# Loads of the experts' weights and the block plan moved between the last attention batch and the expert stage

## The edit

SyncE issues the weight pieces two at a time, with a wait for the two before, and all ten pieces and five biases before the expert stage, where the kernel before issued pieces 8 and 9 and biases 2 to 4 inside that stage. The load of `bo2b` comes at block 24 instead of block 11. On VectorE the block plan follows the ranks directly; the split of `v` comes behind the plan's steps and the gates behind the tables. On TensorE the two matmuls of the tables use bank 6 and come ahead of the whole `forward`; 24 idle matmuls stand in front of them, and 4 behind the transform instead of 26.

```diff
--- before.py
+++ after.py
@@ -800,21 +800,28 @@
             load_convolution()
             sp.wait_ge(S["pv"], NG * B)
             load_experts(sp, 0)
-            sp.wait_ge(e_in[0], 16)
             load_experts(sp, 1)
             sp.wait_ge(e_in[0], 32)
+            load_experts(sp, 2)
+            load_experts(sp, 3)
             store(B - 1)
-            load_experts(sp, 2)
-            sp.wait_ge(e_in[1], 16)
-            load_experts(sp, 3)
+            sp.wait_ge(e_in[1], 32)
+            load_experts(sp, 4)
+            load_experts(sp, 5)
             store_T(B - 1)
             sp.wait_ge(S["x1_out"], 16 * B)
             sp.wait_ge(S["ln2_done"], NT * B)
             load_biases(sp, 0)
-            for n in range(4, EARLY_PIECES):
-                sp.wait_ge(e_in[(n - 1) // CC], 16 * ((n - 1) % CC + 1))
-                load_experts(sp, n)
             load_biases(sp, 1)
+            sp.wait_ge(e_in[2], 32)
+            load_experts(sp, 6)
+            load_experts(sp, 7)
+            load_biases(sp, 2)
+            sp.wait_ge(e_in[3], 32)
+            load_experts(sp, 8)
+            load_experts(sp, 9)
+            load_biases(sp, 3)
+            load_biases(sp, 4)
             sp.wait_ge(S["xn2T_out"], 16 * B)
             sp.wait_ge(S["spare_clear"], 16)
             sp.wait_ge(U["wo_in"], 16)
@@ -1219,6 +1226,11 @@
                     idle_pair(idle16, P, halves=False)
                     idle_pair(idle16, P, halves=False)
 
+            def idle_full(count):
+
+                for n in range(count):
+                    pe.matmul(PS[:, 7, :], Fwd[:, HI, 0, 0:P], Fwd[:, HI, 0, :], start=True, stop=True)
+
             clock_up()
             pe.wait_ge(ident_in, 16)
             transposed_x(0)
@@ -1241,18 +1253,14 @@
             transposes(pe, 0)
             counts(B - 1, 3)
             pe.wait_ge(S["counts_in"], B)
-            pe.wait_ge(U["v2_lo"], 1)
-            pe.wait_ge(U["vx_sb"], 4)
-            for part in range(3):
-                transform_part(pe, v2, part, part // 2, part % 2, U["vf_ps"])
+            idle_full(24)
             pe.wait_ge(r_pool, 1)
             pe.wait_ge(r_dve, PLAN_STEPS)
             for n in range(2):
-                last = pe.matmul(PS[:, 4, 128 * n:128 * n + NBLK], ones[:, :], spread[:, n, :], start=True, stop=True)
+                last = pe.matmul(PS[:, 6, 128 * n:128 * n + NBLK], ones[:, :], spread[:, n, :], start=True, stop=True)
             last.then_inc(r_ps, 1)
-            transform_part(pe, v2, 3, 1, 1, U["vf_ps"])
-            for n in range(26):
-                pe.matmul(PS[:, 7, :], Fwd[:, HI, 0, 0:P], Fwd[:, HI, 0, :], start=True, stop=True)
+            forward(pe, 0)
+            idle_full(4)
 
         def attention_scalar(act):
             def split_x(b):
@@ -1799,10 +1807,12 @@
                                          op0=ALU.mult, op1=ALU.subtract)
                 assert tables + 2 == made[0]
                 assert tables == PLAN_STEPS
+                split_v_low(dve, 0)
                 dve.wait_ge(r_ps, 1)
-                dve.tensor_scalar(block_expert[:, :], PS[:, 4, 0:NBLK], float(NE - 1), None, ALU.min
+                dve.tensor_scalar(block_expert[:, :], PS[:, 6, 0:NBLK], float(NE - 1), None, ALU.min
                                   ).then_inc(r_tab, 1)
-                dve.tensor_copy(block_row[:, :], PS[:, 4, 128:128 + NBLK]).then_inc(r_tab, 1)
+                dve.tensor_copy(block_row[:, :], PS[:, 6, 128:128 + NBLK]).then_inc(r_tab, 1)
+                route_gates(B - 1)
 
             def clear_queries(g):
                 dve.memset(f(qs[:, GH * g:GH * g + GH, :]), 0.0).then_inc(q_zero, 1)
@@ -1844,8 +1854,6 @@
                 route_choice(B - 1, part)
             for part in range(2):
                 ranks(dve, B - 1, 3, part)
-            split_v_low(dve, 0)
-            route_gates(B - 1)
             block_tables()
 
         def attention_gpsimd(pool):
@@ -2027,17 +2035,8 @@
                 for u in range(RING):
                     n = RING * i + u
                     load_block(sp, n, rows[u], after=n - AHEAD + 1)
-                    if n == AHEAD - 1:
-                        load_biases(sp, 2)
+                    if n == 2 * AHEAD:
                         sp.dma_start(bo2b[:, :], bo2.partition_broadcast(P)).then_inc(U["wo_in"], 16)
-                    if n == AHEAD:
-                        load_biases(sp, 3)
-                    if n == AHEAD + 1:
-                        load_experts(sp, 8)
-                    if n == AHEAD + 2:
-                        load_experts(sp, 9)
-                    if n == AHEAD + 3:
-                        load_biases(sp, 4)
             sp.wait_ge(U["wo_in"], 32)
 
         def experts_tensor(pe):
```

## What the kernel has to compute

```python
x = x + attention(layernorm(x)) * silu(mlp(layernorm(x)))
xn = layernorm(x)
s = long_convolution(xn)                      # batches of 512 tokens, by a transform of 512 points
h = gelu(xn @ wg1 + bg1)
probs = softmax((h @ wg2 + bg2)[:, :20])
top_vals, top_idx = top_k(probs, 2)
gates = zeros(N, 20).at[arange(N)[:, None], top_idx].set(top_vals)
for e in range(20):                           # We[e] is 256 x 256, be[e] has 256 values
    y = y + gates[:, e:e + 1] * (xn @ We[e] + be[e])
x = x + s * silu(y)
```

## The kernel as it stood

| | |
|---|---|
| time, median of 3 runs | 1005.51 us (997.64 to 1015.99) |
| profiled execution, its own time | 1000.02 us |
| its span in the profile | 998.3 us |
| TensorE busy in the span | 931.3 us (93%) |
| VectorE busy | 688.3 us (69%) |
| ScalarE busy | 467.5 us (47%) |
| GpSimd busy | 359.9 us (36%) |
| mean granted clock of TensorE | 0.982 of full speed |

### One profiled run, no edit

The page is one execution under the profiler, slowest core; times in us unless marked ns, Lnnn a source line. Parts: engine busy times, 40 slices in busy tenths (PEclk is TensorE's granted clock), DMA queues, the critical chain, the costliest instruction groups (busy, mean ns, idle before and its releaser), DMA issues.

```text
span 998.3 us, 18482 instructions
## 1 busy us (share of the span) xinstructions
PE 931.3 (93%) x5870; PEld 717.9 (72%) x5870; DVE 688.3 (69%) x1475; ACT 467.5 (47%) x871; POOL 359.9 (36%) x605
## 2 busy tenths in 40 slices
PE   8789999999999999999999999986798998999996
PEld 5666876775776776686686676675677887788885
DVE  6475577677677577667667556656376438899998
ACT  4446555555546536636635644543232334444441
POOL 5214313713613622532451452353000034855550
PEclk9899999999999999999999999998899999999999
DMA  7946846544644634734624542067877652444431
GB/s 277 126 143 85 180 149 89 128 148 66 128 169 66 118 137 92 118 121 107 96 91 146 85 119 65 3 221 235 276 253 233 212 185 95 129 140 144 140 110 52
DMA packets 88184, 136.66 MB, mean 137 GB/s; under 512 B 9987, under 2 KB 63939, under 8 KB 86084
## 3 DMA queue, kind: packets, MB, share of 16 engines
q1 hardware_dynamic: 69348, 100.49, 41.1%
q10 hardware_dynamic: 12640, 18.75, 5.5%
q0 software_dynamic: 6144, 16.79, 5.3%
HBM read 79.36 MB, written 55.57 MB: 135 GB/s over the span
## 4 chain that ended last, share of the span: by engine, by line
PE 30%; issue 29%; POOL 17%; DVE 11%; DMA 5%; ACT 2%; SPq 1%; POOLq 0%; DVEq 0%; ACTq 0%
PE PS L2065 7%; POOL PT L1875 6%; PE PS L1080 4%; POOL slots_in L665 4%; PE PS L1066 4%; PE PS L829 3%; POOL h L1858 3%; PE PS L1038 3%; DVE tmp L481 3%; DMA Wes<-We 2%; PE PS L317 2%; PE PS L373 2%; POOL yg L2294 2%; PE PS L2051 2%; POOL idle_p L1869 2%
## 5 line engine op out<-in xcount | busy, mean ns | idle before, releaser
L1584 DVE TENSOR_REDUCE Mneg<-PS 128x2 f32<-128x1024 f32 (+2 forms) x192 | 194.9, 1043 | 60.4 <-PE PS L1042 59.2
L1332 ACT ACTIVATE PT<-PS 128x512 f32<-128x512 f32 (+1 forms) x384 | 172.4, 530 | 111.6 <-PE PS L1066 109.7
L1869 POOL TENSOR_TENSOR idle_p<-neghalf 128x1 f32<-128x1 f32 x128 | 24.7, 193 | 302.5 <-ACT PT L1332 302.5
L1038 PE MATMUL PS<-ks,qs 96*128 96x256 f32 (+3 forms) x512 | 118.0, 339 | 3.2 <-issue 2.1
L1066 PE MATMUL PS<-qs,ks 96*128 96x512 f32 (+3 forms) x512 | 118.5, 349 | 2.7 <-ACT PT L1332 1.5
L2294 POOL DMA_INDIRECT yg<-slots_out,pos x64 | 93.4, 1459 | 64.6 <-DVE tmq L514 46.8
L1066 PEld LDWEIGHTS PS<-qs,ks 96*128 96x128 f32 x512 | 85.4, 188 | 37.5 <-ACT PT L1332 19.1
L829 PE MATMUL PS<-xnT,Wgu 128*128 128x512 f32 x384 | 103.3, 410 | 5.8 <-DVE h L1520 5.8
L1875 POOL TENSOR_SCALAR_AFFINE_SELECT PT<-PT 128x256 f32<-128x256 f32 x256 | 99.0, 410 | 0.0
L829 PEld LDWEIGHTS PS<-xnT,Wgu 128*128 128x128 f32 x384 | 69.9, 191 | 28.9 <-DVE h L1520 9.2
L1080 PE MATMUL PS<-PT,V 128*32 128x512 f32 (+3 forms) x1024 | 85.5, 440 | 4.3 <-POOL PT L1875 3.3
(11 more groups left out here) (243 smaller groups left out, 1603.5 us busy)
## 6 DMA issues: line engine op xcount, KB each, us to landing
qs<-qk_parts SPq DMA_DIRECT2D x96, 128.0 KB
ks<-qk_parts SPq DMA_DIRECT2D x96, 128.0 KB
slots_out<-yb ACTq DMA_DIRECT2D x28, 384.0 KB, 3.2
xb<-slots_in SPq DMA_DIRECT2D x81, 128.0 KB, 2.9
qk_parts<-qhl SPq DMA_DIRECT2D x16, 512.0 KB, 2.7
qk_parts<-khl SPq DMA_DIRECT2D x16, 512.0 KB, 3.1
xn2T_parts<-xn2T SPq DMA_DIRECT2D x8, 1024.0 KB, 4.9
xT<-xn2T_parts ACTq DMA_DIRECT2D x7, 1024.0 KB
```

The costliest lines, as they stand in the source:

```text
L1038: pe.matmul(out, qs[:, hd, P * qt:P * qt + P], ks[:, hd, 0:keys], start=n % a_bank == 0, stop=False, skip_group_check=True)
L1332: act.activation(PT[:, g % 2, j, 512 * n:512 * n + width], PS[:, 4 + n, 0:width], ACT.Exp, scale=SCALE).then_inc(S["exped"], 1)
L1584: dve.tensor_reduce(out=Mneg[:, 0, qt, heads[0]:heads[-1] + 1], in_=all_of, op=ALU.max, axis=AX.X, negate=True).then_inc(S["maxed"], 1)
```

## Measured

The kernel needs nearly the same time, 0.45% less.

| | before | changed |
|---|---|---|
| time, median | 1005.62 us (997.64 to 1018.17, 20 runs) | 1000.40 us (995.87 to 1015.41, 20 runs) |
| ratio | | 0.9955, 95% interval 0.9935 to 0.9975 |
| span of the profiled execution | 998.3 us | 994.6 us |
| TensorE busy | 931.3 us | 931.1 us |

The ratio is worth 4.5 us of 1005.6 (2.5 to 6.5 us by the interval). TensorE is busy for the same time; what changed is where it waits, and at which clock its matmuls run.

The account below looks back on a forecast made before the run. The scatter, then the first blocks' loads, bound the expert stage's start; afterwards TensorE sets the pace, except for one hole. Terms -6.2 + 2 = -4 us took 1005.5 to 1001 us, range 993 to 1010.

Parts of the forecast that it names:

- The hole goes: Expert stage, blocks 12 to 14: TensorE's 4.5 us wait and 2 x 0.85 us of slow matmuls go, 6.2 us gained.
- The stage's start is set by the scatter of the last tokens: Expert stage's start: bounded by GpSimd's unchanged scatter, and behind it the first blocks' loads; no size given.
- The late transform: Before the expert stage: transform ends near 699 us, ScalarE's blocks 3 to 5 go out 4 to 5 us later; 2 us charged.
- the forecast's faster loads of a free queue: Expert stage's start: with some slack, they absorb part of the late loads' four to five microseconds; no separate size.
- The other way that was named: Expert stage's start: TensorE idles twice, blocks 3 to 5 come 5 us late, clock falls; 8 us lost, 1008 us, within 2%.

Follow-up runs that it names:

- a second kernel with the changed code up to there: Changed kernel with the 1 MB load of the next transposed rows issued behind turn 10, not turn 4, of the expert stage; 1005.73 us, ratio 0.9952.

## Afterwards

### Why the prediction was right, and where a step of it was not

Forecast was a gain of 4 us, from 1005.5 to 1001 us; measured were 1000.4 us and a ratio of 0.9955 (0.9935 to 0.9975), or 4.5 us.

**The main cause.** The gain comes from 2.5 MB of experts' weights and biases that were loaded during the expert stage's first blocks and are now loaded ahead of it. Before, they filled the DMA engines there (busy share 1.04, 339 GB/s at 712 to 723 us), the load of a block behind them took 6.95 us, TensorE stood 4.5 us, and its granted clock was 0.69 in that stretch. From VectorE's last operation on block 1 to that on block 13 it took 20.1 us before and 13.0 us after. Three kernels separate this from the rest of the change. With only the loads moved, the ratio was 0.9967 (0.9934 to 1.0000) and the stretch 13.9 us. With only the block plan and TensorE's order changed, it was 1.0002 (0.9975 to 1.0030) and 19.7 us. With the five transfers replaced by zeros that GpSimd writes, and nothing else moved, it was 13.0 us and the ratio 0.9915 (0.9883 to 0.9947).

**The hole goes, worth 6.2 us.** Right, and a little small: 7.1 us. The forecast summed one wait of 4.5 us and two blocks' matmuls at the lower clock, 1.7 us. The wait was as forecast, and the slower work was 2.6 us: TensorE was busy for 15.6 us of that stretch before and 13.0 us after, as the transposes ahead of and between these matmuls were slower too (0.69, 0.43 and 0.43 us in place of 0.22 each).

**The stage's start is set by the scatter of the last tokens, which the change leaves alone.** This step failed on both counts. Before the change the scatter did not set it: the last one landed 2.45 us after its start with no engine waiting for it, and SyncE came from a weight load and its register reads and issued its first block load only at 3.9 us. And although the scatter's instructions are unchanged, its landing is not: after the change it landed at 5.35 us, SyncE waited 4.4 us for it, and issued at 5.6 us. With the loads moved and TensorE's old order it landed at 5.1 us, and both queues waited; with 1 MB of the biases taken away from beside the scatter it landed at 2.4 us. So the moved bytes delay the landing of rows that another queue writes. They are not all that moves it: with the old loads beside it, it was 2.45 us in the kernel before, 4.05 us with the plan and TensorE's order changed and 4.1 us with the five transfers of the expert stage replaced by zeros, and what made that difference was not tried. Here the Trainium skill bears on it, "DMA: Bandwidth & Descriptors", section "Queues, rings and completion order": each DMA engine takes its queues in turn, a packet at a time. The traces agree as far as they go, as the landing was late where the engines' busy share in the 3 us behind the last scatter's start was 1.00 (changed) and 0.99 (loads alone) and early where it was 0.28 (1 MB less); the turns themselves no run here shows.

**The late transform costs 2 us through ScalarE's loads of blocks 3 to 5.** The size was about right and the mechanism wrong, so that it came out is luck. The measured loss, from the last scatter's start to VectorE's operation on block 1, is 2.0 us between the two profiles (13.8 against 11.8 us). One profile is not sure to a few tenths: a second kernel with the changed code up to there took 13.2 us, and the one with the five transfers replaced by zeros, whose loads ahead of the stage are the old ones, 12.4 us. Counted from the last scatter's start the transform ended at 4.6 us where the forecast had 5.6 us, as its 48 matmuls ran in 6.0 us and not in the 7 us that were allowed; ScalarE's loads came 3.2 us later and not 4 to 5; and nobody waited for blocks 3 to 5. TensorE waited 3.9 us for blocks 0 to 2, which SyncE loads behind the scatter. The 2.0 us add up otherwise: block 2's load was issued 1.7 us later, took 0.7 us less (2.8 us in place of 3.5, the forecast's faster loads of a free queue), and the first work behind it took 1.05 us more, at the lower clock. The four idle matmuls behind the transform ended at 697.1 us, and TensorE stood until 701.0 and then took 1.54 us for six transposes and 1.85 us for four matmuls. With 20 idle matmuls in place of 4 they took 0.88 and 1.13 us, and block 1 came 1.5 us sooner (0.9 us sooner than in that second kernel), with the scatter landing as late as in the changed kernel (5.2 us, 5.35 there). The late transform is only the next limit behind that: once the landing was made 3 us shorter, TensorE waited for ScalarE and for block 3, and at most 0.7 us of it was gained.

**The other way that was named: blocks 3 to 5 come 5 us late, the clock falls at the stage's start, and 8 us are lost.** The clock did fall at the stage's start, and cost 1.05 us; the rest of that loss did not come.

**A term that was not in the forecast.** In the profile of the changed kernel 3.0 us were given back between block 13 and block 83, where VectorE waited 6.2 us in all for stores of results (2.3 us before); two of them took 5.5 and 5.9 us. The second of these stands in ScalarE's queue behind a load of 1 MB; with that load moved 36 blocks on, the wait at its old place vanished and one behind the new place came, with a store of 7.1 us. Of the first no experiment shows the cause. The 3.0 us don't follow the change: kernels with the old loads took 82.5 and 84.7 us for these blocks, the one with five of them replaced by zeros 85.8 us, and kernels with the new ones 82.9 to 85.5 us. What sets in a given execution how late such a store is was not tried.

That the profile's stretches give -2.1 us and the timed runs -4.5 us (-2.5 to -6.5) fits with that: one profile of each kernel holds a last stretch that varies by 3 us from kernel to kernel, and the change's own terms are -7.1 and +2.0 us, which is -5.1 us.

### What to carry to other kernels

When bulk loads under a stage hurt it, moving them ahead helps by the whole hole only if the place they go to has room: look which landing is waited for there, since a scatter or store on another queue can land later beside them even if its issue doesn't move (2.45 us before, 5.35 us after). An instruction that the change leaves alone is not a time that it leaves alone. Cover a known wait ahead of a matmul stage with enough idle matmuls to reach the first real one; four ended 3.9 us short and twenty closed it, which the profiles showed as 0.9 to 1.5 us and the times could not resolve. And in a comparison of two profiles, count each stretch from an event that the change can't move; here the difference of the spans, 3.7 us, held 1.7 us that was there before the changed code ran.

### What the runs showed of the hardware that was not expected

- Eight scatters of GpSimd, issued at the same pace in every kernel, had landed 2.4 us after the last one's start with 1 MB of biases taken from beside them, 2.45 to 4.1 us with the old loads (2.45 before; 4.05 with the plan and TensorE's order alone and 4.1 with five transfers taken away), and 5.0 to 5.35 us with all the new loads. The Trainium skill's "DMA: Bandwidth & Descriptors", section "Latency and other measured facts", says that HBM access takes longer at high load; the direction agrees, but no run here separates that from the queues' turns.
- A store of 384 KB behind a load of 1 MB in the same queue took 4.5 to 6.6 us in seven kernels (4.5 before, 5.9 changed) and 7.1 us with the load at its later place; without the load ahead of it the first of these took 3.2 us, and the median of these stores in the changed kernel is 3.4 us.
- With 3.9 us of idle time ahead of it, the first work of TensorE ran slower (1.85 us for four matmuls, 1.13 us without the idle time), and the mean granted clock of the 10 us from the first transposes on was 0.85, against 1.00 with twenty idle matmuls ahead of them: part of that stretch was at the lower of the clock's two levels, 1.2 and not 2.4 GHz. The Trainium skill's "TensorE: Matmul & The Clock Gate", Part 1, says that the throttled rate is the default and activity releases it; the trace agrees.
